# First token half normalised and turned ahead of the second half's statistics and of the text product

**Trace summary.** One profiled execution on the slowest core, in us unless ns is written; L12 is line 12 of the kernel. 1 busy time (PEld: TensorE's weight loads), 2 busy tenths in 40 slices (PEclk: granted clock), 3 DMA queues, 4 the chain that ended last, 5 costly groups with the idle time before them and its releaser, 6 DMA issues.

```text
span 111.6 us, 1880 instructions; the slowest of 8 cores (110.3 to 111.6 us)
## 1 busy us (share of the span) xinstructions
PE 102.2 (92%) x678; PEld 87.6 (79%) x678; DVE 82.2 (74%) x233; ACT 68.6 (61%) x138; POOL 20.0 (18%) x34
## 2 busy tenths in 40 slices
PE   5997999979899999897979899999999997999990
PEld 5993769878688898896867667677777795999990
DVE  5849787898999999899609939958766775483341
ACT  5004789485986999990055479694462925775740
POOL 7033008900397400000015300000000000200000
PEclk9999999999999999999999999999999999999999
DMA  2999999999810000000000000000000000000000
GB/s 77 172 258 330 303 308 335 317 320 336 283 56 6 3 0 0 0 0 6 0 0 3 0 0 0 0 0 6 0 0 0 0 0 0 0 0 6 0 0 24
DMA packets 1704, 8.78 MB, mean 79 GB/s; under 512 B 192, under 2 KB 576, under 8 KB 1312
## 3 DMA queue, kind: packets, MB, share of 16 engines
q1 hardware_dynamic: 1552, 8.61, 25.7%
q10 hardware_dynamic: 144, 0.07, 0.3%
HBM read 8.61 MB, written 0.07 MB: 78 GB/s over the span
## 4 chain that ended last, share of the span: by engine, by line
PE 50%; DVE 26%; DMA 6%; ACT 6%; issue 5%; POOL 3%; SPq 1%; DVEq 0%; ACTq 0%
PE ps L612 7%; PE ps L620 6%; DMA ctxT<-ctxT_dram 6%; DVE max_cols L1113 4%; DVE act L1036 3%; PE ps L519 3%; PE ps L520 3%; PE ps L521 3%; DVE amax L1014 3%; PE ps L528 3%; POOL xs L270 3%; PE ps L530 2%; PE ps L529 2%; PE ps L442 2%; PE ps L446 2%
## 5 line engine op out<-in xcount | busy, mean ns | idle before, releaser
L311 PE MATMUL ps<-ones 128*128 128x128 f32 x220 | 29.4, 294 | 1.3 <-POOL minus_half L242 1.3
L311 PEld LDWEIGHTS ps<-ones 128*128 128x128 f32 x220 | 28.5, 210 | 1.4 <-POOL minus_half L242 1.3
L818 ACT ACTIVATE E<-ps 128x512 f32<-128x512 f32 x16 | 9.7, 605 | 7.4 <-PE ps L521 6.7
L1122 DVE TENSOR_TENSOR P_lo<-E,P_hi 128x512 fp32r<-128x512 f32 x16 | 10.9, 689 | 4.1 <-ACT P_hi L820 3.9
L834 ACT ACTIVATE hid<-ps,small 128x128 f32<-128x128 f32 x32 | 9.1, 367 | 4.5 <-PE ps L612 4.5
L1113 DVE TENSOR_REDUCE max_cols<-ps 128x1 fp32r<-128x1024 f32 x8 | 9.4, 1216 | 2.8 <-PE ps L485 2.8
L612 PE MATMUL ps<-x4T,w 128*128 128x128 f32 x64 | 8.6, 278 | 0.4 <-DVE x4T L1172 0.4
L620 PE MATMUL ps<-w,hid 128*128 128x128 f32 x64 | 8.3, 275 | 0.0
L612 PEld LDWEIGHTS ps<-x4T,w 128*128 128x128 f32 x64 | 7.8, 192 | 0.6 <-DVE x4T L1172 0.6
L1014 DVE TENSOR_REDUCE amax<-ps 128x1 f32<-128x512 f32 x12 | 7.9, 686 | 0.0
L620 PEld LDWEIGHTS ps<-w,hid 128*128 128x128 f32 x64 | 7.7, 192 | 0.0
(11 more groups left out here) (211 smaller groups left out, 217.9 us busy)
## 6 DMA issues: line engine op xcount, KB each, us to landing
w<-w_dram SPq DMA_DIRECT2D x2, 2048.0 KB, 23.1
watt<-watt_dram SPq DMA_DIRECT2D x1, 1792.0 KB, 13.6
wf<-wf_dram SPq DMA_DIRECT2D x1, 576.0 KB, 8.1
xs<-x_dram SPq DMA_DIRECT2D x2, 256.0 KB, 4.6
b<-b_dram SPq DMA_DIRECT2D x1, 512.0 KB, 26.6
ctxT<-ctxT_dram SPq DMA_DIRECT2D x1, 384.0 KB, 7.0
ctx<-ctx_dram SPq DMA_DIRECT2D x1, 384.0 KB, 14.3
small<-small_dram SPq DMA_DIRECT2D x1, 88.0 KB, 14.3
```

The lines of the kernel that those rows point to most:

```text
L311: mm(ps[:, bank, 0:P], ones[:, :], ones[:, :], start=True, stop=True)
L818: i = af(E[:, t, :], o, ACT.Exp, scale=SM_SCALE)
L1122: v.tensor_tensor(P_lo[:, t, :], E[:, t, :], P_hi[:, t, :].bitcast(fp32), ALU.subtract).then_inc(lo_dve, 1)
```

**Timings so far.**

- time, median of 3 runs: 113.31 us (113.0 to 114.51)
- the profiled execution: time, span of its slowest core: 113.39 us, 111.6 us
- spans of the 8 cores: 110.3 to 111.6 us
- busy over the span: PE, DVE, ACT, POOL: 92%, 74%, 61%, 18%
- share of the chain that ended last: PE, DVE, DMA, ACT, POOL: 50%, 26%, 6%, 6%, 3%

**Computes.**

```python
x = x + _L0_xattn_ref(_layernorm(x), ctx_768, Wv, bv, Wt, bt)

def _L0_xattn_ref(visual_features, text_features, Wv, bv, Wt, bt):
    v = einsum('bsd,hd->bsh', visual_features, Wv) + bv      # 8 x 128 tokens, 128 -> 64
    t = einsum('bsd,hd->bsh', text_features, Wt) + bt        # 8 x 128 tokens, 96 -> 64
    dots = einsum('bih,bjh->bij', v, t)
    vn, tn = norm(v, axis=-1), norm(t, axis=-1)
    return dots / maximum(vn[:, :, None] * tn[:, None, :], 1e-8)

x = x + _L0_ffn_ref(_layernorm(x), ...)    # weights rounded to 4 bits in blocks of 32
```

**Change tried.** The first layer norm's inverse deviation, a power on the Pool, becomes a root on ScalarE and a reciprocal on VectorE. VectorE finishes the statistics and the normalisation of half 0 before it starts on half 1. TensorE turns half 0 and computes its visual product ahead of the text product, with three matmuls on constants behind each and three fewer at the start. The squared norms of visual half 0 come ahead of those of the text, and three semaphores are split by index so that they can. VectorE takes the reciprocals of visual norms 0 ahead of the weight maxima, and those of visual norms 1 ahead of the first cosines. ScalarE's list follows. The Pool makes both additions ahead of the three weight scalings.

```diff
-        WARM = {"first loads": 18, "second layer norm": (4, 4), ...
+        WARM = {"first loads": 15, "first tokens": (3, 3), "second layer norm": (4, 4), ...
 # Pool
-            def rstd_pow(k):
-                b = slice(k * HB, (k + 1) * HB)
-                pool.wait_ge(var_ready, k + 1)
-                g.tensor_tensor(out=rstd[:, b], in0=mv[:, b, 1], in1=minus_half[:, b], op=ALU.pow).then_inc(rstd_ready, 1)
...
-            rstd_pow(0)
-            rstd_pow(1)
...
             add_cosines(0)
-            back_to_scale(0)
             add_cosines(1)
-            back_to_scale(1)
-            back_to_scale(2)
+            for w in range(3):
+                back_to_scale(w)
 # TensorE
-            pe.wait_ge(ld["small0"], 16)
-            pe.wait_ge(ld["ctxT"], 16)
-            for h in range(2):
-                mm(ps[rows_of(h), 0, :], s0("WtT", C), text[:, :, h, :], start=True, stop=True).then_inc(t_ps, 1)
...
             turn_tokens(0)
+            keep_clock_up(7, WARM["first tokens"][0])
+            pe.wait_ge(ld["small0"], 16)
+            visual(0)
+            keep_clock_up(7, WARM["first tokens"][1])
+            pe.wait_ge(ld["ctxT"], 16)
+            for h in range(2):
+                mm(ps[rows_of(h), 0, :], s0("WtT", C), text[:, :, h, :], start=True, stop=True).then_inc(t_ps, 1)
             pe.wait_ge(halves_ready, 1)
+            pe.wait_ge(vsq_ready, 1)
+            squared_norms(vsq, range(0, 2), 1)
+            turn_tokens(1)
             pe.wait_ge(tsq_ready, 1)
             squared_norms(tsq, range(HB), 0)
-            visual(0)
-            turn_tokens(1)
-            pe.wait_ge(vsq_ready, 1)
-            squared_norms(vsq, range(0, 2), 1)
+            visual(1)
             text_rows(0)
-            visual(1)
+            text_rows(1)
             pe.wait_ge(t_ready, 1)
-            pe.wait_ge(norm_ready, 1)
             dot_products(0)
             pe.wait_ge(vsq_ready, 2)
             squared_norms(vsq, range(2, 4), 2)
-            text_rows(1)
-            pe.wait_ge(norm_ready, 2)
+            pe.wait_ge(norm_ready[1], 1)
             dot_products(1)
 # ScalarE
-            act.wait_ge(ld["small0"], 16)
-            act.wait_ge(t_ps, 2)
-            af(tsq[:, :], ps[:, 0, :], ACT.Square, bias=s0("bt", P)).then_inc(tsq_ready, 1)
...
+            deviations(0, 1)
             take_tokens(0)
+            deviations(1, 2)
+            act.wait_ge(ld["small0"], 16)
+            square_visual(0)
+            act.wait_ge(t_ps, 2)
+            af(tsq[:, :], ps[:, 0, :], ACT.Square, bias=s0("bt", P)).then_inc(tsq_ready, 1)
+            norms(1)
+            take_tokens(1)
             af(tT[:, :], ps[:, 0, :], ACT.Identity, bias=s0("bt", P)).then_inc(t_ready, 1)
             norms(0)
-            square_visual(0)
-            take_tokens(1)
-            norms(1)
-            norm_products(0, 2)
             square_visual(1)
-            norm_products(2, HB)
+            norm_products(0, HB)
+            norms(2)
             weights_back(0)
-            norms(2)
+            norm_products(HB, NB)
             weights_back(1)
-            norm_products(HB, NB)
             weights_back(2)
 # VectorE
+            def reciprocal_deviations(h, n):
+                dve.wait_ge(std_ready, n)
+                link(v.reciprocal(rstd[:, h * HB:(h + 1) * HB], std[:, h * HB:(h + 1) * HB]))
+
+            for h in range(2):
+                first_stats(h)
+                reciprocal_deviations(h, h + 1)
+                for b in range(h * HB, (h + 1) * HB):
+                    normalise(b).then_inc(xn_ready, 1)
...
+            take_visual(0)
+            reciprocal_norms(1)
             dve.wait_ge(ld["wf"], 16)
             for w in range(2):
                 link(weight_maxima(w))
                 weight_scales(w)
             reciprocal_norms(0)
-            take_visual(0)
-            n = mark(weight_maxima(2))
-            reciprocal_norms(1)
-            dve.wait_ge(dve_done, n)
+            link(weight_maxima(2))
             weight_scales(2)
+            take_visual(1)
+            reciprocal_norms(2)
             weight_integers(0)
-            take_visual(1)
-            weight_integers(1)
...
             cosines(0)
-            reciprocal_norms(2)
+            weight_integers(1)
+            cosines(1)
             weight_integers(2)
-            cosines(1)
             second_stats(0)
             second_stats(1)
```

More of the change, by code:

```diff
@@ L133, in xattn_ffn_two_layers @@
         dve_done, halves_ready = sem("dve_done"), sem("halves_ready")
-        var_ready, rstd_ready, xn_ready = sem("var_ready"), sem("rstd_ready"), sem("xn_ready")
+        var_ready, xn_ready = sem("var_ready"), sem("xn_ready")
         t_ps, tsq_ready, t_ready = sem("t_ps"), sem("tsq_ready"), sem("t_ready")
-        nsq_ps, norm_ready, rn_ready, cos_ready = sem("nsq_ps"), sem("norm_ready"), sem("rn_ready"), sem("cos_ready")
+        nsq_ps, norm_ready, rn_ready = ([sem(f"{name}_{k}") for k in range(3)] for name in ("nsq_ps", "norm_ready", "rn_ready"))
+        cos_ready = sem("cos_ready")
         cos_added = sem("cos_added")
@@ L183, in xattn_ffn_two_layers @@
         Y_BANKS = (5, 6)
-        WARM = {"first loads": 18, "second layer norm": (4, 4), "token integers": 7, "up scale": 6,
+        WARM = {"first loads": 15, "first tokens": (3, 3), "second layer norm": (4, 4), "token integers": 7, "up scale": 6,
                 "quantisation": {2: 24, 3: 22, 4: 6}, "attention layer norm": 8,
@@ L335, in squared_norms @@
                     i = mm(ps[:, NSQ_BANKS[n], k * P:(k + 1) * P], sq[:, k * P:(k + 1) * P], halves[:, :], start=True, stop=True)
-                i.then_inc(nsq_ps, 1)
+                i.then_inc(nsq_ps[n], 1)
             def visual(g):
@@ L346, in text_rows @@
             def text_rows(g):
-                pe.wait_ge(rn_ready, 1)
+                pe.wait_ge(rn_ready[0], 1)
                 for j in range(HB):
@@ L377, in _ @@
             squared_norms(vsq, range(2, 4), 2)
-            text_rows(1)
-            pe.wait_ge(norm_ready, 2)
+            pe.wait_ge(norm_ready[1], 1)
             dot_products(1)
             pe.wait_ge(ld["watt"], 16)
-            pe.wait_ge(norm_ready, 3)
+            pe.wait_ge(norm_ready[2], 1)
             for f in range(2):
@@ L656, in norms @@
             def norms(k):
-                act.wait_ge(nsq_ps, k + 1)
+                act.wait_ge(nsq_ps[k], 1)
                 out = norm_place(norm, k).rearrange("p (g h j) -> p g h j", g=2, h=2) if k == 0 else (
                     norm_place(norm, k).rearrange("p (h j) -> p h j", h=2))
-                af(out, norms_of(k), ACT.Sqrt, bias=nsq_min[:, 0:1]).then_inc(norm_ready, 1)
+                af(out, norms_of(k), ACT.Sqrt, bias=nsq_min[:, 0:1]).then_inc(norm_ready[k], 1)
             def weights_back(w):
@@ L669, in norm_products @@
                 act.wait_ge(rt_ps, g + 1)
-                act.wait_ge(rn_ready, 2 + g)
+                act.wait_ge(rn_ready[1 + g], 1)
                 for b in range(b0, b1):
@@ L673, in norm_products, with deviations @@
                        ).then_inc(cosr_ready, 1)
-            def deviations(g):
-                act.wait_ge(var_ready, 3 + g)
+            def deviations(g, n):
+                act.wait_ge(var_ready, n)
                 af(std[:, g * HB:(g + 1) * HB], mv[:, g * HB:(g + 1) * HB, 1], ACT.Sqrt).then_inc(std_ready, 1)
@@ L699, in _ @@
             af(ctxT_hi[0:C, :], ctxT[:, :], ACT.Copy).then_inc(ctxT_hi_ready, 1)
-            deviations(0)
+            deviations(0, 3)
             for f in range(2):
@@ L704, in _ @@
                    ).then_inc(AB_ready, 1)
-            deviations(1)
+            deviations(1, 4)
             take_values(0)
@@ L876, in _, with first_stats @@
             v.memset(Bh[C:CW, :, D:BW], 1.0).then_inc(rows_const, 1)
-            for h in range(2):
+            def first_stats(h):
                 dve.wait_ge(ld[f"x{h}"], 16)
@@ L883, in _ @@
                 norm_stats(h * HB, (h + 1) * HB)
[L884 to L887, removed]
+            def reciprocal_deviations(h, n):
[6 more added lines that the diff above has]
+                    normalise(b).then_inc(xn_ready, 1)
             def reciprocal_norms(k):
-                dve.wait_ge(norm_ready, k + 1)
-                v.reciprocal(norm_place(rn, k), norm_place(norm, k)).then_inc(rn_ready, 1)
+                dve.wait_ge(norm_ready[k], 1)
+                v.reciprocal(norm_place(rn, k), norm_place(norm, k)).then_inc(rn_ready[k], 1)
             def take_visual(g):
@@ L968, in block_max @@
                 return v.tensor_reduce(amax[:, 0, h:h + 1], half(xn, h), AX.XY, ALU.max, apply_absolute_value=True)
[L970 to L974, removed]
+            reciprocal_deviations(0, 3)
             for b in range(2):
                 normalise(b)
-            reciprocal_deviations(1)
+            reciprocal_deviations(1, 4)
```

**Outcome.** Change in run time: +1.5%.

| | before | after |
|---|---|---|
| time, median of 20 runs each | 113.77 us | 115.21 us |
| ratio after to before, 95% interval | | 1.0154 (1.013 to 1.0177) |
| the profiled execution: time, span of its slowest core | 113.39 us, 111.6 us | 115.79 us, 114.0 us |
| busy over the span: PE, DVE, ACT, POOL | 92%, 74%, 61%, 18% | 91%, 73%, 61%, 16% |

The kernel became slower by 1.54%, or 1.75 us. This ratio is taken over the fast runs alone; the medians in the table, with some slow runs among them, lie 1.44 us apart. The two profiled executions lie 2.4 us apart, since that of before is 0.4 us under its median and that of after 0.6 us over it. In both the slowest is core 3, on which a load came late: the second half of x before, the first half after.

A forecast was written before the change was run, and what follows sets the result against it. From first loads to second layer norm, a relay between engines was taken as the bound. About 1.2 us lost up to the second half's statistics, less 0.2 us slack, gave 113.3 + 1.0 = 114.3 us, between 112.6 and 115.6 us.

The forecast's parts named there:

- late cosines: On VectorE: first cosines near 17.8 instead of 16.29 us, second near 19.7 instead of 18.32 us.
- Text product behind the first tokens: On TensorE: first transposes, visual product and six warm matmuls go ahead; text product begins near 10.4, not 8.77 us.
- Early first half: On VectorE: first four tokens normalised from about 6.1 to 7.3 us; second four end near 10.3 us, some 0.4 us earlier.
- Two waits on VectorE: Before weight maxima, about 2 us standing still for visual norms' root (12.6 us); before first cosines, a second, unsized wait.
- The Pool's order as a gain: Between the Pool's two additions: 0.79 us scaling gained back; second addition ends near 21.6 instead of 20.66 us.
- 0.2 us of slack: Behind the second half's statistics: of about 1.2 us lost, 0.2 us taken off, leaving 1.0 us at the end.
- The way to the other side: Norm roots arrive earlier, VectorE waits nowhere behind 12.6 us: 113.0 us, or 112.4 us if visual norms also come sooner.

**Why the prediction was right on the direction and short on the size.**

The forecast was 114.3 us from 113.3, a loss of 1.0 us; measured were 1.75 us. The late cosines were foreseen, if too small; the Pool's new order was booked as a gain and was a loss.

**The main cause.** What the change put ahead of ready work in TensorE's and VectorE's lists made the cosines late: with the six matmuls on constants left out and VectorE's list put in an order without the two waits, the changed kernel fell from 1.0154 to 1.0028 of the time before, which is 1.4 of the 1.75 us. The second cosines, in the medians of the cores at 17.40 us before and 19.13 us after, came back to 17.67 us. The Pool's new order cost another 0.6 us: with it undone as well, the ratio was 0.9972 (0.9941 to 1.0002). What is left of the change then, the root on ScalarE, the first half finished first and TensorE's and ScalarE's new lists, measured as a gain of 0.3 us, with an interval from 0.7 us to no gain at all.

**Text product behind the first tokens: right, and the lateness too small.** The forecast had it 1.6 us later, 10.4 instead of 8.77 us. In the medians of the cores it went from 7.85 to 10.04 us, 2.2 us later. The forecast read the slowest core, on which text and tokens were both late (the text product at 8.77 us); on five of the eight cores it started at 7.5 to 7.9 us. Leaving out the matmuls on constants brought the text 0.93 us forward and the second cosines 0.96 us, so this is on the path.

**Early first half: worth less than the slowest core showed.** The forecast had the normalisations start 2.3 us earlier, at 6.1 instead of 8.44 us. (Its 6.8 us, given as their start before, is the end of the Pool's power; none ran on that core ahead of 8.44 us.) They began at 8.44 us because the second half's statistics stood ahead of them, and that half came 0.9 to 1.6 us later there than on the other cores. On those they began at 6.84 to 7.56 us, and the new order starts them at 6.2 to 6.4 us on seven cores. Besides, TensorE was busy with its first matmuls on constants until 6.4 to 7.8 us after the change. A gain of a microsecond or less at the head of a list met a delay of 2 us in what follows.

**Two waits on VectorE: right.** The forecast said that VectorE would stand still at two reciprocals of norms that the change moved ahead of ready work. They cost 1.45 and 1.56 us of standing still (2 us had been put on the first). VectorE was busy for 13.3 of the 16 us from 8 to 24 us before the change and for 11.8 after it. With its list reordered these waits fell from 3.0 to 0.6 us and the kernel to 1.0078 of the time before: 2.4 us less waiting brought 0.9 us, so not every microsecond of it was one of the kernel.

**The Pool's order as a gain, and 0.2 us of slack: wrong.** The forecast counted on the 0.79 us scaling that stood between the additions: in its sum the second cosines start 1.38 us later and the second addition ends only 0.94 us later, so 0.44 us is won back. On the slowest core the addition ended 2.33 us behind the start of its cosines before and 2.29 us after, so 0.04 us was won: the addition started sooner, but beside a rounding on VectorE it took 1.52 instead of 1.26 us. The sum also let the second half's statistics start 0.3 us behind the end of that addition, without a reason; it was 0.02 us before and 0.04 us after. And it took off 0.2 us for slack behind them, where there was none: the scalings, moved behind the additions, ran into the second layer norm. There the first normalisation on VectorE took 1.02 us instead of 0.34, and ended 0.08 us after the Pool's last scaling. With the Pool's order alone put into the kernel before, that kernel got slower, 1.0053 (1.0018 to 1.0088); with the scalings cut to a twelfth in the changed kernel, the normalisations took their old time and the ratio fell to 1.0112. The Trainium skill, page "SBUF — State Buffer", section "SBUF: two separate sides", says that VectorE and GpSimd (the Pool) share a pair of ports under an exclusive lock, which a GpSimd instruction, or a VectorE instruction in a two-port mode or with two inputs in SBUF (against a GpSimd instruction that reads SBUF), keeps for its whole length if it starts first, while the other waits. The trace agrees in what it can show, the delay and its end: 1.02 beside 0.34 us, the difference gone where the Pool's scalings were over before the normalisation began. This stretch of 0.68 us is the term that the sum left out. Another was too small: on the slowest core the second half's statistics started 1.83 us later (22.51 against 20.68 us), where the forecast had 1.2 us. Together they make 2.5 us, near the 2.4 us between the two profiled executions; by the ratio of times the loss was 1.75 us.

**The way to the other side**, that the norm roots come early, VectorE waits nowhere and the kernel gets faster (113.0 us), did not come true: VectorE waited twice. With the waits and the matmuls on constants taken away the kernel still stood at 1.0028 of the time before; only with the Pool's order of before as well was it at 0.9972.

What stays open: the 0.3 us by which the kernel lies under the one before, with the matmuls left out, VectorE's list reordered and the Pool's order undone, are not clear of the interval. The ScalarE root was not tried by itself, nor the text product put back to the front of TensorE's list; only the matmuls on constants ahead of it were taken out.

**What to carry to other kernels.**

An instruction that waits for another engine belongs behind the ready work of its own list, above all on the engine whose work fills the stretch: here two reciprocals of 0.18 us, each put ahead of work that was ready, made 3.0 us of waits, and a new order of that list gave 0.9 us back. Starting one branch earlier is worth what the later of the branches that meet allows; look at where they join, and at all cores, before giving the other branch away. And when work is moved on the Pool, look at what VectorE does in its new place, not only at the Pool's own path.

**What the hardware showed.**

VectorE and the Pool held each other up in both directions, on tensors that have nothing in common. VectorE's normalisation of 128x128 took 1.02 instead of 0.34 us beside a scaling on the Pool. In the run with VectorE's list reordered, its rounding of the third weights, started 0.17 us behind the Pool's addition, took 1.52 instead of 0.53 us. And where the rounding had started first, by 0.16 to 0.17 us in the changed kernel, the Pool's addition took 1.52 us instead of 1.26. Statistics (0.87 us for four) kept their time beside the Pool's scalings. A pair of normalisations that began 0.15 us ahead of the end of a scaling, in the kernel before, still took its 0.60 us. The length of a VectorE instruction is therefore to be read together with the Pool's line at the same time.
